# Biases written two groups at a time into three PSUM banks, and the last tile of each odd group normalised on ScalarE, in a graph network's node stage

## The chip, the cores and the metric

One core of a Trainium2 chip runs one program. The metric is the device time of one execution in microseconds (us), median of the runs shown. A core has a matrix engine (TensorE, PE in the profile, its weight loads PEld), a vector engine (VectorE, DVE), an activation engine (ScalarE, ACT), a general engine (GpSimd, POOL) and an engine that only issues transfers here (SyncE, SP). They run in parallel, each in its own program order, and meet at semaphores.

## The reference

50,000 nodes and 50,000 edges with 128 features each go through two graph layers. Only the first step of layer 0 is touched:

```
h = maximum(layernorm(x), 0)                     # per row of 128, eps 1e-5
transf = h @ W_node + b_node                     # [50000, 128]
msgs = norm * relu(transf[senders] + edges @ W_edge + b_edge)
agg = segment_sum(msgs, receivers) + relu(transf + root_emb) / receiver_degree
x = x + relu(agg)                                # then layer 1, a mean-like sum and [h, agg] @ weight
```

All is float32. The receivers are sorted; the senders are random, so their rows of transf are gathered from DRAM.

## The kernel before, in words

Rows are padded to 392 tiles of 128, and four tiles (T = 4) make one of 98 groups (GROUPS). The kernel runs in four stages: histograms of the senders (to about 108 us), the **node stage** (about 112 to 310 us), layer 0 (to about 843 us) and layer 1. The node stage writes `table0`, a row of transf and one scale per node, which layer 0 gathers; it starts only when all of table0 has landed.

In each engine the stage is a loop of units. In unit u an engine does each step for the group u minus the step's lag; `grp(i, u, lag)` gives it. For one group g the steps and lags are:

- SP, lag 0 (`load_nodes`, L558): load x into `xb`, eight buffers. It waits until the rows of group g - 8 are normalised (`n_h` at g - 7), and for the load four groups earlier.
- DVE, lag 0 (L865): statistics of four tiles, `bn_stats`; lag 1 (L853) `bn_aggr`; lag 2, `rs` = 1/sd (L850) and `nb` = -mean/sd (L857), which raises `n_coef`. `rs` and `nb` have four slots, so this waits for `n_h`. Lag 5 (L875): DVE copies the scale column into `ya`, once the write of table0 four groups earlier has landed (`t0_out`). Every second or third unit it also does a step of other preparation (`order_checks`, `run_lengths`, `choices`).
- ACT, lag 1 (L1301): sd = sqrt(var + eps); then lag 6 (L1308): copy the finished PSUM bank into `ya`, raising `n_evac`; then lag 4 (L1316): `hT` = relu of the transposed rows; then (L1323) issue the DMA of `ya` to table0.
- POOL, in its own loop (L641): h = x * rs + nb for four tiles, raising `n_h`.
- PE, lag 3 (L1109): transpose the four tiles of `h` into bank 4 or 5. It waits for `n_h`, and for the `hT` of the group two before (`n_hT`). Lag 5: `affine` (L1132, L1137), the bias and the four products with `wn`, into bank 6 or 7. Each product is two matmuls in the profile.

The bias is a matmul too, of `ones3` (3 x 128, bf16) with `bias4` (3 x 512, bf16), as the bias is held in three bf16 parts. It writes a whole bank of four tiles, and the products add to it:

```
mm(out_bank[:, :], ones3[:, :], bias4[:, b, :, :].rearrange("k j f -> k (j f)"),
   start=True, stop=False, skip_group_check=True)
for j in range(T):
    for rows, w in pairs:
        ins = mm(out_bank[:, j * D:(j + 1) * D], rows[:, j * P:(j + 1) * P], w, ...)
```

So PE repeats four transposes, one bias, eight product matmuls. Bank 2 holds a histogram that DVE has read before its loop begins (`deg_sum`). Layer 0 and layer 1 have their own steps, with the same helper in layer 0 for the edges (L1132, L1137), L1172 for sums over one-hot picks, L1250 and L1252 for transposes, L1412 for the normalisation on ACT with the functions Identity and Sqrt in one loop.

Of the kernel before, what the change touches and what calls it, by code (L numbers as in the profile page):

```python
# [12 lines left out]
P = 128  # L13
D = 128
NODES = 50000
T = 4
GROUPS = -(-NODES // (P * T))
# [19 lines left out]
def gnn_kernel(nc: bass.Bass, x, edgeT, srcT, dstT, dst_cur, dst_next, dst_first, group_tile_in, tile_no_in,  # L37
# [4 lines left out]
    ACT = mybir.ActivationFunctionType  # L42
# [17 lines left out]
    with ctx:  # L60
# [3 lines left out]
        def sem(name):  # L64
# [127 lines left out]
        bank = [banks[:, i, :] for i in range(8)]  # L192

        names = """consts_in idx_in order_in started_rdy chosen_rdy rel_psum rel_used bias_rdy setup ones_rdy a_psum a_rdy order_chain wide_rdy runs_in runs_rdy runs_psum idx_rdy bad_psum flag_rdy tables_rdy deg_sum deg_sqrt
            hot_rdy sign_rdy clamp_rdy sign_hot clamp_hot hist_done x_in0 x_in1 x_in2 x_in3 n_bn n_stats n_sd n_rs n_coef n_h n_tp n_hT n_mm
            n_evac n_col t0_out0 t0_out1 t0_out2 t0_out3
            g_in0 g_in1 g_in2 g_in3 e_in0 e_in1 e_in2 e_in3 y_in0 y_in1 y_in2 y_in3 xl_in0 xl_in1 xl_in2
            xl_in3 emm_done sum_rdy msg_rdy pick_rdy seg_done l_scale q_rdy v_rdy x1_rdy l_bn l_stats l_sd l_rs
# [33 lines left out]
        def ring_places_of(u, lag, j):  # L232

            place = eighth(u, lag) * T + j
            return (place, RING + place) if place < SPAN - 1 else (place,)

        def edge_bank(slot):

# [286 lines left out]
        @block.sync  # L525
        def _(sp):
            for dst, src in ((src_i, srcT), (iota, iota_in), (first_i, dst_first), (tile_base, tile_base_in)):
                sp.dma_start(dst[:, :], src).then_inc(S["idx_in"], 16)
            for dst, src in ((dst_i, dstT), (ident, ident_in), (wn, w_node), (we, w_edge),
                             (b_rows, b_out)):  # L530
                sp.dma_start(dst[:, :], src).then_inc(S["consts_in"], 16)
            sp.dma_start(w1[:, :, :], w_out.rearrange("(k p) f -> p k f", p=P)).then_inc(S["consts_in"], 16)
            for r in range(3):
                for k, b in enumerate((b_node, b_edge, root)):
                    sp.dma_start(brow[r:r + 1, k, :], b).then_inc(S["consts_in"], 16)
            for dst, src in ((before, before_in), (group_tile, group_tile_in), (cur_i, dst_cur),
                             (next_i, dst_next)):
                sp.dma_start(dst[:, :], src).then_inc(S["order_in"], 16)
            sp.dma_start(tile_no[:, :, :], tile_no_in).then_inc(S["order_in"], 16)
            sp.dma_start(dst_rows_i[:, :, :], dst_rows_in).then_inc(S["order_in"], 16)  # L540
            dst_lines = dst_rows_in.rearrange("r c e -> r (c e)")
            for rows, part, source in (
                    (slice(0, K98), slice(HALO, HALO + 4 * P), dst_lines),
                    (slice(1, K98), slice(0, HALO), dst_lines[0:K98 - 1, 4 * P - HALO:]),
                    (slice(0, 1), slice(0, HALO), dst_lines[K98 - 1:K98, 4 * P - HALO:]),
                    (slice(0, K98 - 1), slice(HALO + 4 * P, HALO + 4 * P + 2), dst_lines[1:K98, 0:2]),
                    (slice(K98 - 1, K98), slice(HALO + 4 * P, HALO + 4 * P + 2), dst_lines[0:1, 0:2])):
                sp.dma_start(run_ids[rows, part], source).then_inc(S["runs_in"], 16)

            def load_nodes(i, u):  # L550
                g = grp(i, u, 0)
                if g:
                    g, slot, r = g

                    need(sp, S["n_h"], g - 7)

                    need(sp, S[f"x_in{slot}"], 16 * r)
                    sp.dma_start(xb[:, eighth(u, 0), :, :], rows4(x, g)).then_inc(S[f"x_in{slot}"], 16)  # L558

            rounds(sp, load_nodes, 0)  # L560


            for k in range(4):
                sp.wait_ge(S[f"t0_out{k}"], 16 * LAPS[k])

            bad_n = flag_of(sp)
            with sp.If(bad_n > 0):
                general_loads(sp, 0)

            def load_layer0(i, u):  # L570
                g = grp(i, u, 0)
                if g:
                    g, slot, r = g

                    need(sp, S["emm_done"], g - 3)
                    sp.dma_start(edge[:, slot, :], edgeT[:, bass.ds(g * (T * P), T * P)]).then_inc(
                        S[f"e_in{slot}"], 16)
                n = grp(i, u, 3)
                if n:
                    n, slot, r = n  # L580

                    need(sp, S["q_rdy"], n - 3)
                    sp.dma_start(flat(ya[:, slot, :, :]), own_rows(sp, bad_n, n)).then_inc(S[f"y_in{slot}"], 16)
                n = grp(i, u, 4)
                if n:
                    n, slot, r = n

                    need(sp, S["x1_rdy"], n - 3)
                    sp.dma_start(xb[:, slot, :, :], rows4(x, n)).then_inc(S[f"xl_in{slot}"], 16)


            sp.wait_ge(S["n_h"], GROUPS)
            rounds(sp, load_layer0, 4)


            for k in range(4):
                sp.wait_ge(S[f"x1_out{k}"], 16 * LAPS[k])
                sp.wait_ge(S[f"t1_out{k}"], 16 * LAPS[k])

            with sp.If(bad_n > 0):  # L600
                general_loads(sp, 1)

            def load_layer1(i, u):
                g = grp(i, u, 0)
                if g:
                    g, slot, r = g

                    need(sp, S["o_y"], g - 7)

                    need(sp, S[f"xx_in{slot}"], 16 * r)  # L610
                    sp.dma_start(flat(xb[:, eighth(u, 0), :, :]), runs4(x1_dram, g)).then_inc(S[f"xx_in{slot}"], 16)


            sp.wait_ge(S["x1_rdy"], GROUPS)
            rounds(sp, load_layer1, 0)
# [3 lines left out]
        def _(pool):  # L619
# [16 lines left out]
            for g in range(GROUPS):  # L636
                slot = g % 4
                pool.wait_ge(S["n_coef"], g + 1)
                need(pool, S["n_tp"], g - 3)
                for j in range(T):  # L640
                    ins = G.tensor_scalar(h[:, slot, j, :], xb[:, g % 8, j, :], rs[:, slot, j:j + 1],  # L641
                                          nb[:, slot, j:j + 1], ALU.mult, ALU.add)
                ins.then_inc(S["n_h"], 1)
# [35 lines left out]
        def _(dve):  # L679
# [160 lines left out]
            def node_step(i, u):  # L840
# [4 lines left out]
                if b:  # L845
                    m, mslot, mr = b

                    dve.wait_ge(S["n_sd"], m + 1)
                    need(dve, S["n_h"], m - 3)
                    V.reciprocal(rs[:, mslot, :], sd[:, mslot, :]).then_inc(S["n_rs"], 1)  # L850
                if a:
                    for j in range(T):
# [222 lines left out]
        def _(pe):  # L1075
# [25 lines left out]
            def node_step(i, u):  # L1101
                g = grp(i, u, 3)
                if g:
                    g, slot, r = g

                    pe.wait_ge(S["n_h"], g + 1)
                    need(pe, S["n_hT"], g - 1)
                    for j in range(T):
                        ins = nc.tensor.transpose(bank[4 + slot % 2][:, j * P:(j + 1) * P], h[:, slot, j, :],  # L1109
                                                  ident[:, :])  # L1110
                    ins.then_inc(S["n_tp"], 1)
                g = grp(i, u, 5)
                if g:
                    g, slot, r = g

                    pe.wait_ge(S["n_hT"], g + 1)
                    need(pe, S["n_evac"], g - 1)
                    affine(bank[6 + slot % 2], 0, [(hT[:, slot % 2, :], wn[:, :])], S["n_mm"])
                if i * U + u == 42:
                    pe.wait_ge(S["bad_psum"], 1)  # L1120
                    mm(bank[1][:, 0:1], ones[:, :], bad[:, 4:5], start=True, stop=True).then_inc(S["bad_psum"], 1)
                if i * U + u == 64:
                    pe.wait_ge(S["runs_rdy"], 1)
                    for c in range(4):
                        ins = nc.tensor.transpose(bank[3][:, c * K98:(c + 1) * K98], run_len[:, c * P:(c + 1) * P],
                                                  ident[0:K98, 0:K98])
                    ins.then_inc(S["runs_psum"], 1)
# [155 lines left out]
        def _(act):  # L1283
# [12 lines left out]
            def node_step(i, u):  # L1296
# [6 lines left out]
                if g:  # L1303
                    g, slot, r = g

                    act.wait_ge(S["n_mm"], g + 1)
                    need(act, S[f"t0_out{slot}"], 16 * r)
                    A(ya[:, slot, :, 0:D], bank[6 + slot % 2][:, :].rearrange("p (j f) -> p j f", f=D),  # L1308
                      ACT.Copy).then_inc(S["n_evac"], 1)
                g = grp(i, u, 4)  # L1310
                if g:
                    g, slot, r = g
# [184 lines left out]
```

## Time and profile before

| | |
|---|---|
| median of 3 runs | 1363.8 us (1361.57 to 1364.81) |
| the profiled execution | 1367.3 us, its span 1365.5 us |
| node stage, first statistics to last evacuation | 111.9 to 310.4 us |
| busy over the span | PE 88%, DVE 85%, ACT 73%, POOL 73% |
| TensorE's granted clock over the span | 0.962 of full speed |

The times in the rows below are microseconds from the span's start, and durations in microseconds. The end of a matmul is modelled, so successive starts tell its pace better than its duration. A bracket at the end of a row is the idle time before it and what ended that. "xN" is the number of instructions merged into a row.

### The profile page before, as it was taken

How to read it: one execution, taken by the hardware profiler on the slowest of the kernel's cores; microseconds unless marked ns; L12 is line 12 of the kernel's file. 1: busy time of each engine (PE TensorE's matmuls, PEld its weight loads, DVE VectorE, ACT ScalarE, POOL GpSimd, SP SyncE). 2: the span in 40 equal slices, each digit the busy share in tenths (PEclk: the TensorE clock that was granted, in tenths of full speed). 3: DMA queues.
4: the chain of work that ended last, by engine and by line, in shares of the span. 5: the costliest groups of instructions: out<-in, count | busy, mean ns of one | idle time of the engine just before them, and what ended most of it. 6: DMA issues, size and time to landing. Idle time of an engine off the chain costs nothing.

```text
span 1365.5 us, 35309 instructions
## 1 busy us (share of the span) xinstructions
PE 1202.1 (88%) x8474; PEld 988.2 (72%) x8474; DVE 1155.4 (85%) x4633; ACT 992.0 (73%) x3437; POOL 1003.3 (73%) x1229
## 2 busy tenths in 40 slices
PE   6895999996999888888989981899999999999997
PEld 3444777774777666666666761899998989998997
DVE  8998888765999989989899985488888888888897
ACT  6883666662788888888888874477777777776776
POOL 4875999986777777777777762777777777777771
PEclk9997999998999999999999996899999999999999
DMA  4003898875999999999999994265555555555653
GB/s 133 1 1 110 275 281 267 269 235 181 290 309 314 315 316 307 320 310 316 309 315 304 309 288 156 54 161 149 164 156 161 157 159 154 162 161 147 161 162 107
DMA packets 267868, 288.27 MB, mean 211 GB/s; under 512 B 27228, under 2 KB 179655, under 8 KB 267659
## 3 DMA queue, kind: packets, MB, share of 16 engines
q1 hardware_dynamic: 148490, 131.12, 32.3%
q10 hardware_dynamic: 94080, 102.99, 21.7%
q0 software_dynamic: 25088, 51.63, 15.4%
q8 instruction: 101, 1.65, 0.5%
q14 instruction: 109, 0.88, 0.3%
HBM read 182.66 MB, written 102.96 MB: 209 GB/s over the span
## 4 chain that ended last, share of the span: by engine, by line
PE 31%; POOL 30%; issue 14%; DVE 11%; DMA 10%; ACT 2%; ACTq 0%; DVEq 0%; SPq 0%; POOLq 0%
POOL gath L621 19%; PE bank L1137 13%; PE bank L1172 11%; DMA gath<-table,src_use 7%; POOL ring L621 6%; POOL h L641 5%; DVE gath L287 4%; DMA ring<-table,src_use 2%; DVE low_hot L281 2%; PE bank L1250 2%; PE bank L1109 2%; PE bank L1252 2%; PE bank L1132 1%; DVE pick L929 1%; DVE v L981 1%
## 5 line engine op out<-in xcount | busy, mean ns | idle before, releaser
L1172 PEld LDWEIGHTS bank<-ring,pick 128*128 128x128 f32 x3344 | 408.6, 197 | 116.6 <-issue 115.4
L621 POOL DMA_INDIRECT ring<-table,src_use x392 | 375.0, 957 | 150.9 <-issue 139.9
L621 POOL DMA_INDIRECT gath<-table,src_use x392 | 379.0, 967 | 129.5 <-issue 111.9
L1172 PE MATMUL bank<-ring,pick 128*128 x3344 | 430.2, 284 | 48.8 <-DMA ring<-table,src_use 27.9
L929 DVE TENSOR_TENSOR pick<-bank,rel 128x512 f32<-128x512 f32 x418 | 267.9, 686 | 112.0 <-PE bank L1172 85.2
L1398 ACT ACTIVATE agg<-bank,scales 128x128 f32<-128x128 f32 x392 | 111.7, 368 | 136.5 <-PE bank L1172 135.8
L641 POOL TENSOR_SCALAR h<-xb,rs,nb 128x128 f32<-128x128 f32 x392 | 178.2, 469 | 24.8 <-DVE nb L857 23.2
L1338 ACT ACTIVATE q<-ya,scales 128x128 f32<-128x128 f32 x392 | 125.3, 390 | 73.9 <-DVE scales L961 65.3
L1370 ACT ACTIVATE h<-x,bi,sc 128x128 f32<-128x128 f32 x392 | 161.4, 494 | 0.6 <-ACT h L1370 0.5
L1137 PE MATMUL bank<-w,hT 128*128 128x128 f32 x784 | 156.9, 282 | 5.0 <-DVE x L1017 3.5
L1201 PE MATMUL bank<-gath,ident 128*128 128x512 f32 x196 | 108.5, 636 | 51.3 <-DMA gath<-table,src_use 51.2
L1137 PE MATMUL bank<-w,aT 128*128 128x128 f32 x784 | 151.6, 275 | 0.0
L1137 PEld LDWEIGHTS bank<-w,hT 128*128 128x128 f32 x784 | 118.6, 191 | 13.1 <-issue 9.2
L1137 PEld LDWEIGHTS bank<-w,aT 128*128 128x128 f32 x784 | 119.0, 192 | 0.0
L1425 ACT ACTIVATE junk<-x 128x128 f32<-128x128 f32 x392 | 115.9, 309 | 3.4 <-DVE x L1017 3.4
L1360 ACT ACTIVATE ring<-bank,gath 128x128 f32<-128x128 f32 x418 | 115.8, 357 | 0.0
L1137 PE MATMUL bank<-we,edge 128*128 128x128 f32 x784 | 115.2, 291 | 0.0
L1137 PE MATMUL bank<-wn,hT 128*128 128x128 f32 x784 | 115.1, 290 | 0.0
L1059 DVE SCALAR_TENSOR_TENSOR x<-x,inv,xb 128x128 f32<-128x128 f32 x392 | 111.9, 348 | 3.4
L1137 PEld LDWEIGHTS bank<-we,edge 128*128 128x128 f32 x784 | 96.4, 194 | 23.0 <-issue 23.0
L1137 PEld LDWEIGHTS bank<-wn,hT 128*128 128x128 f32 x784 | 96.3, 193 | 22.6 <-issue 22.6
L981 DVE SCALAR_TENSOR_TENSOR v<-bank,scales,q 128x128 f32<-128x128 f32 x392 | 108.2, 339 | 0.2 <-issue 0.2
(135 smaller groups left out, 2071.4 us busy)
## 6 DMA issues: line engine op xcount, KB each, us to landing
xb<-in_x SPq DMA_DIRECT2D x196, 256.0 KB, 4.8
table<-ya ACTq DMA_DIRECT2D x98, 258.0 KB, 4.2
ya<-table SPq DMA_DIRECT2D x98, 258.0 KB, 4.5
edge<-in_edgeT SPq DMA_DIRECT2D x98, 256.0 KB
x_dram<-x ACTq DMA_DIRECT2D x98, 256.0 KB
table<-h ACTq DMA_DIRECT2D x98, 256.0 KB
xb<-x_dram SPq DMA_DIRECT2D x98, 256.0 KB
out<-x ACTq DMA_DIRECT2D x98, 256.0 KB
```

The source lines that it names most:

```text
L621: pool.indirect_dma_start(out=dst, out_offset=None, in_=table, in_offset=bass.IndirectOffsetOnAxis(ap=col, axis=0)).then_inc(landed, 16)
L641: ins = G.tensor_scalar(h[:, slot, j, :], xb[:, g % 8, j, :], rs[:, slot, j:j + 1], nb[:, slot, j:j + 1], ALU.mult, ALU.add)
L929: return V.tensor_tensor(pick[:, par, first:first + size, :], count.unsqueeze(1).to_broadcast([P, size, P]), rel_flat[:, bass.ds(n * (SPAN ...
L981: ins = V.scalar_tensor_tensor(v[:, j, :], sums_out(0, slot % 2, j)[:, 0:D], scale_of(1, n, j), q[:, slot % 2, j, :], ALU.mult, ALU.add)
L1059: ins = V.scalar_tensor_tensor(x1[:, slot, j, :], x1[:, slot, j, :], inv[:, slot, j:j + 1], xb[:, eighth(u, 7), j, :], ALU.mult, ALU.add)
L1137: ins = mm(out_bank[:, j * D:(j + 1) * D], rows[:, j * P:(j + 1) * P], w, start=b is None and j == 0 and w is pairs[0][1], stop=True, skip ...
L1172: return mm(sums_out(layer, par, j), pick[:, par, k * T + j, :], ring_flat[:, k * w:][:, bass.ds(place[j], w)], start=k == 0 and j % in_ba ...
L1338: ins = A(q[:, slot % 2, j, :], ya[:, slot, j, 0:D], ACT.Relu, scale=scale_of(0, n, j))
L1360: ins = A(msgs[:, place, 0:D], edge_bank(slot)[:, j * D:(j + 1) * D], ACT.Relu, scale=gath[:, eighth(u, 1), j, D:D + 1])
L1370: ins = A(h[:, slot, j, :], x1[:, slot, j, :], ACT.Relu, bias=bi1[:, slot, j:j + 1], scale=sc1[:, slot, j:j + 1])
L1398: ins = A(agg[:, slot % 2, j, :], bank[4 + slot % 2][:, j * D:(j + 1) * D], ACT.Copy, scale=scale_of(2, n, j))
L1425: ins = A(junk[:, j, :], x1[:, slot, j, :], ACT.Square, accum_out=ss[:, slot, j:j + 1])
```

## The change

PE writes the biases of groups g and g + 1 one after the other when g is even, into the banks that `node_bank` names (6, 7 and 2 in turn), ahead of the wait for `n_hT`; for odd g it goes from the transposes straight to the products. The bias of g + 1 goes into the bank of g - 2, whose evacuation is awaited. On odd groups POOL normalises three tiles and ACT the fourth, between its evacuation and its `hT`, with the function Identity; it raises `n_h_last`. PE, DVE and SP wait for that semaphore as well where they waited for `n_h`.

```diff
+        def node_bank(g):
+            return bank[(6, 7, 2)[g % 3]]
...
                     need(sp, S["n_h"], g - 7)
+                    need(sp, S["n_h_last"], (g - 7) // 2)
...
             sp.wait_ge(S["n_h"], GROUPS)
+            sp.wait_ge(S["n_h_last"], GROUPS // 2)
...
-                for j in range(T):
+                for j in range(T - g % 2):
                     ins = G.tensor_scalar(h[:, slot, j, :], xb[:, g % 8, j, :], rs[:, slot, j:j + 1],
...
                     need(dve, S["n_h"], m - 3)
+                    need(dve, S["n_h_last"], (m - 3) // 2)
                     V.reciprocal(rs[:, mslot, :], sd[:, mslot, :]).then_inc(S["n_rs"], 1)
...
                     pe.wait_ge(S["n_h"], g + 1)
+                    if g % 2:
+                        pe.wait_ge(S["n_h_last"], g // 2 + 1)
                     need(pe, S["n_hT"], g - 1)
...
+                    if g % 2 == 0:
+                        need(pe, S["n_evac"], g - 1)
+                        if g == 2:
+                            pe.wait_ge(S["deg_sum"], 1)
+                        for k in range(2):
+                            mm(node_bank(g + k)[:, :], ones3[:, :],
+                               bias4[:, 0, :, :].rearrange("k j f -> k (j f)"),
+                               start=True, stop=False, skip_group_check=True)
                     pe.wait_ge(S["n_hT"], g + 1)
-                    need(pe, S["n_evac"], g - 1)
-                    affine(bank[6 + slot % 2], 0, [(hT[:, slot % 2, :], wn[:, :])], S["n_mm"])
+                    for j in range(T):
+                        ins = mm(node_bank(g)[:, j * D:(j + 1) * D], hT[:, slot % 2, j * P:(j + 1) * P], wn[:, :],
+                                 start=False, stop=True, skip_group_check=True)
+                    ins.then_inc(S["n_mm"], 1)
...
-                    A(ya[:, slot, :, 0:D], bank[6 + slot % 2][:, :].rearrange("p (j f) -> p j f", f=D),
+                    A(ya[:, slot, :, 0:D], node_bank(g)[:, :].rearrange("p (j f) -> p j f", f=D),
                       ACT.Copy).then_inc(S["n_evac"], 1)
+                g = grp(i, u, 2)
+                if g and g[0] % 2:
+                    g, slot, r = g
+                    act.wait_ge(S["n_coef"], g + 1)
+                    need(act, S["n_tp"], g - 3)
+                    A(h[:, slot, T - 1, :], xb[:, g % 8, T - 1, :], ACT.Identity, bias=nb[:, slot, T - 1:T],
+                      scale=rs[:, slot, T - 1:T]).then_inc(S["n_h_last"], 1)
```

## Rows read from the trace of the kernel before

**Rows 1.** The page: span, and busy time, share and instructions of each engine

```profile
span 1365.5 us, 35309 instructions
PE 1202.1 (88%) x8474; PEld 988.2 (72%) x8474; DVE 1155.4 (85%) x4633; ACT 992.0 (73%) x3437; POOL 1003.3 (73%) x1229
```

**Rows 2.** Timeline, PE: the node stage's transposes of groups 5 and 97

```profile
128.21 0.60 PE L1109 MATMUL bank<-ident,h 128*128 128x128 f32 x4
...
304.93 0.60 PE L1109 MATMUL bank<-ident,h 128*128 128x128 f32 x4
```

**Rows 3.** Busy time by stretch: length, engines (instructions), clock, DMA share, GB/s

```profile
128.30:304.90 176.60, 172.37 (x1203) 134.13 (x1202) 141.18 (x1027) 120.59 (x274) 165.77 (x364) 1.00 0.86 264
...
150.00:170.00 20.00, 20.00 (x141) 15.51 (x140) 16.32 (x120) 14.34 (x33) 19.44 (x44) 1.00 0.94 286
210.00:230.00 20.00, 17.78 (x122) 13.26 (x120) 17.26 (x112) 12.35 (x29) 18.24 (x37) 1.00 0.82 251
...
550.00:600.00 50.00, 42.97 (x262) 32.61 (x261) 45.06 (x207) 40.91 (x140) 37.99 (x40) 0.97 0.99 315
```

**Rows 4.** Timeline, PE: one period of the node stage without a wait

```profile
149.66 0.60 PE L1109 MATMUL bank<-ident,h 128*128 128x128 f32 x4
150.19 0.38 PE L1132 MATMUL bank<-bias,ones 3*128 3x512 bf16 x1
150.51 1.16 PE L1137 MATMUL bank<-wn,hT 128*128 128x128 f32 x8
151.50 0.60 PE L1109 MATMUL bank<-ident,h 128*128 128x128 f32 x4
```

**Rows 5.** Waits from 128.2 to 305 us: total, times, longest

```profile
ACT ya L1308 <- PE bank L1137: 42.0, 75, 1.3
DVE ya L875 <- DMA table<-ya: 22.1, 27, 2.7
ACT sd L1301 <- DVE mv L853: 9.7, 14, 1.6
POOL h L641 <- DVE nb L857: 8.8, 11, 2.7
```

**Rows 6.** Timeline, PE: products, transposes and one-hot sums of layer 1

```profile
995.23 0.39 PE L1137 MATMUL bank<-w,aT 128*128 128x128 f32 x2
995.46 0.39 PE L1137 MATMUL bank<-w,hT 128*128 128x128 f32 x2
...
996.59 0.27 PE L1250 MATMUL bank<-ident,h 128*128 128x128 f32 x1
996.70 0.27 PE L1252 MATMUL bank<-ident,agg 128*128 128x128 f32 x1
996.84 2.05 PE L1172 MATMUL bank<-ring,pick 128*128 x16
```

**Rows 7.** Timeline, PE: 24 bf16 products with nothing between them

```profile
310.53 4.14 PE L1153 MATMUL bank<-ring,dst_rows 98*128 98x392 bf16 x24 [0.78 <-ACT ya L1308]
```

**Rows 8.** Timeline, POOL: the first six groups, back to back

```profile
114.50 10.31 POOL L641 TENSOR_SCALAR h<-xb,rs,nb 128x128 f32<-128x128 f32 x24 [13.80 <-DVE nb L857]
```

**Rows 9.** Timeline, ACT: one period of the node stage; two evacuations catching up

```profile
142.38 0.58 ACT L1308 ACTIVATE ya<-bank 128x512 f32<-128x512 f32 x1
...
143.76 0.58 ACT L1308 ACTIVATE ya<-bank 128x512 f32<-128x512 f32 x1
...
149.86 0.60 ACT L1308 ACTIVATE ya<-bank 128x512 f32<-128x512 f32 x1 [0.53 <-PE bank L1137]
150.35 0.59 ACT L1316 ACTIVATE hT<-bank 128x512 f32<-128x512 f32 x1
150.49 0.34 ACTq L1323 DMA_DIRECT2D table<-ya  x1
```

**Rows 10.** Timeline, ACT in layer 1: normalising two tiles, and the next operation

```profile
1005.42 0.89 ACT L1412 ACTIVATE h<-xb,nb,rstd 128x128 f32<-128x128 f32 x2
1006.19 0.31 ACT L1425 ACTIVATE junk<-x 128x128 f32<-128x128 f32 x1
```

**Rows 11.** The page: DMA issues, KB each and us from issue to landing

```profile
xb<-in_x SPq DMA_DIRECT2D x196, 256.0 KB, 4.8
table<-ya ACTq DMA_DIRECT2D x98, 258.0 KB, 4.2
```

**Rows 12.** Timeline: column copy, coefficients, normalisation and transposes after a late write

```profile
141.15 0.17 DVE L875 COPY ya<-c_send 128x4 f32<-128x4 f32 x1 [2.71 <-DMA table<-ya]
...
144.08 0.66 PE L1109 MATMUL bank<-ident,h 128*128 128x128 f32 x4 [0.97 <-POOL h L641]
```

More of the change, by code:

```diff
@@ L194, in gnn_kernel @@
         names = """consts_in idx_in order_in started_rdy chosen_rdy rel_psum rel_used bias_rdy setup ones_rdy a_psum a_rdy order_chain wide_rdy runs_in runs_rdy runs_psum idx_rdy bad_psum flag_rdy tables_rdy deg_sum deg_sqrt
-            hot_rdy sign_rdy clamp_rdy sign_hot clamp_hot hist_done x_in0 x_in1 x_in2 x_in3 n_bn n_stats n_sd n_rs n_coef n_h n_tp n_hT n_mm
+            hot_rdy sign_rdy clamp_rdy sign_hot clamp_hot hist_done x_in0 x_in1 x_in2 x_in3 n_bn n_stats n_sd n_rs n_coef n_h n_h_last n_tp n_hT n_mm
             n_evac n_col t0_out0 t0_out1 t0_out2 t0_out3
```

## The prediction, on record before the result

> **What bounds the kernel now.** I read the page first, to see that no engine fills the span (PE is the busiest, 88%) [rows 1], then the stage that the change touches. From the transposes of group 5 to those of group 97, 92 groups pass in 304.93 - 128.21 = 176.7 us, 1.921 us per group [rows 2]. In that stretch PE is busy 172.4 of 176.6 us, POOL 165.8, DVE 141.2, ACT 120.6, at the full clock, and the transfers fill 0.86 of the DMA engines [rows 3]. So PE is the first suspect, POOL the second, DMA the third.
>
> The timeline shows PE's own period. Without a wait the sequence of four transposes, one bias and eight product matmuls repeats after 151.50 - 149.66 = 1.84 us [rows 4]. The remaining 1.921 - 1.84 = 0.08 us per group, 7.4 us in all, are interruptions. The waits tell where they come from: DVE waits 22.1 us for writes of table0, in front of its column copy, and behind it sd on ACT (9.7 us) and the normalisation on POOL (8.8 us) are late [rows 5]. ACT's 42.0 us on PE confirm that ACT follows PE. Between interruptions PE sets the pace.
>
> **What a bias costs.** Transposes follow each other every 0.11 us (996.59 to 996.70), product matmuls every 0.11 us (a pair of two from 995.23 to 995.46, so 0.23 for two), and the first matmul after a float32 transpose comes 0.14 us later [rows 6]. The mean of the product pace over the period's rows is (1.16 - 0.28)/7 = 0.126, as one step there is longer. At the undisturbed pace four transposes and eight products would take 12 x 0.11 = 1.33 us. The period is 1.84, so a bias between them costs 0.51 us, far over its streaming: it starts 0.20 us after the last transpose (last start 149.66 + 0.60 - 0.27 = 149.99), products start 0.32 us after it, and they lose 0.10 at their first step [rows 4].
>
> What a second bias right behind the first costs, no row shows. The nearest is a run of 24 bf16 matmuls of 392 columns: (4.14 - 0.33)/23 = 0.166 us each, 0.33 being the duration of one [rows 7]. By columns, 512 cost 0.166 x 512/392 = 0.22 us. The ends are 0.22 and 0.51, a full lone bias; nothing lets it be under 0.22, as the columns must stream. I take 0.22, as that row has the same type and no other kind of matmul between.
>
> Here a rule speaks against the change. The rows show that the turns between transposes, bias and products are not hidden (0.20 and 0.32 us, rows 4). The Trainium skill (TensorE: Matmul & The Clock Gate, Step-by-step: what each phase is for) says that PE pulls weight loads ahead of running matmuls, so that the next weights load while this matmul runs. If that held at these turns, a lone bias would cost about its streaming and pairing would give nothing on PE; the trace disagrees at these turns, and I go by it.
>
> **The change, part by part, per pair of groups.**
> - PE now: 2 x 1.84 = 3.68. Removed: one lone bias, 0.51. Added: a second bias in a row, 0.22. Left: 3.39, or 1.695 per group. The even unit takes 1.84 + 0.22 = 2.06, the odd one 1.84 - 0.51 = 1.33. PE's extra wait instruction on odd groups is cleared in its queue ahead of the matmuls, as the present ones are; I cost it at nothing, and if it were exposed it would show as a gap ahead of the odd transposes.
> - ACT's chain. The transposes wait for the hT of two groups before, issued behind an evacuation, which waits for the products. In the period, evacuation 149.86, hT 150.35 with 0.59 ends at 150.94 [rows 9], and PE's next transposes start at 151.50, their weights some 0.11 earlier: 0.45 of slack. In a unit of 1.33 that slack is 0.45 - 0.51 = -0.06, so the short unit is stretched by 0.06 to 0.12. In the long unit the Identity lies ahead of hT. Its price is from layer 1, where two such instructions occupy ACT from 1005.42 to 1006.19, 0.385 each [rows 10]; slack 0.45 + 0.22 - 0.39 = 0.28, enough. The pair is then about 3.48, 1.74 per group. ACT as a whole can do a unit in 143.76 - 142.38 = 1.38 [rows 9], 2.76 + 0.39 = 3.15 per pair, under 3.48.
> - POOL: six groups take 10.31 us, 0.43 per tile, 1.72 per group [rows 8]. With seven tiles per pair it needs 3.0. This alone wins nothing while PE takes 3.68, but at 3.48 the full eight tiles (3.44) would leave no slack to catch up after a late coefficient. The Identity's wait for n_coef costs nothing: the coefficients come right behind the bn_aggr that ACT's sd of the same unit has already awaited, and an evacuation lies between. If DVE is late, evacuation, Identity and hT queue up behind, and PE waits for hT.
> - Bank 2 and the waits of DVE and SP for n_h_last: the fourth tile is done about when POOL's are, with a slack of two groups; nothing. No DMA is added or moved past another; the writes of table0 stay behind hT, so those of odd groups are issued 0.39 later. The column copy that awaits a write has slack. From a write's issue (150.49, rows 9) to the transposes of eight groups later, five periods after 149.66, are 8.4 us at 1.84 and about 8.0 at 1.74. Needed are 4.2 for landing [rows 11] and 144.08 - 141.15 = 2.9 from copy to transposes [rows 12], 7.1. The slack falls from 1.3 to 0.9 us, 0.5 behind an Identity.
>
> **What is late next: DMA.** A group moves 256.0 + 258.0 KB [rows 11], 526,000 bytes. In the stretch without interruption the share was 0.94 at 286 GB/s, in the interrupted one 0.82 at 251, so a full share is 304 to 306 GB/s, and a group costs at least 1.73 us. Layer 0 holds a share of 0.99 [rows 3], so 1.75 can be reached. This is the floor now, just beside PE's and ACT's 1.74. The Trainium skill (DMA: Bandwidth & Descriptors, Specifications) gives an HBM limit of 358 GB/s per core; by it, an estimate, a group would take 1.47 us and DMA would not bind. No stretch read here reaches it.
>
> **Sum.** With two floors at 1.74 and 1.75 and part of the interruptions left (fewer from POOL, more from writes that land late in fuller queues), I take 0.05 above the floor, 1.80 per group, a DMA share of 0.96. This is 92 x (1.921 - 1.80) = 11.1 us, and 0.4 for the groups at both ends. The layers behind start when table0 has landed and move up as they are. The profiled execution of 1367.3 us (span 1365.5) would become 1355.8; it lies 3.5 above the median, so I take the saving from 1363.8: **1352.3 us**. Bounds of the unknown costs: mean 1.75 gives 1347.7, mean 1.86 gives 1357.8.
>
> **The rivals.**
> - No interruptions at all, the mean at 1.75: 1363.8 - 16.1 = 1347.7. For it: POOL gains slack. Against: DVE's waits for writes, which a fuller DMA does not shorten.
> - The second bias isn't overlapped and costs 0.385, its duration in [rows 4]: the pair takes 3.56, 1.78, and with the old 0.08 of interruptions 1.86: 1357.8. Against: rows 7.
> - DMA holds its mean share of 0.86 whatever PE does, as writes only land later: nothing gained, 1363.8. For: the slack above. Against: 0.94 over 20 us, and 0.99 in layer 0 [rows 3]. This is also what the change would give if a lone bias were no cost at all.
> - **Slower.** The Identity sits ahead of hT in ACT's order. If DVE's coefficients are regularly late, its 0.385 is fully exposed on PE in every pair, 49 x 0.385 = 18.9 us, against 49 x 0.29 = 14.2 of bias saved: 1363.8 + 4.7 = 1368.5. It decides once more than 0.29 per pair is exposed. Against: 0.28 of slack in the long unit.
>
> **How the numbers follow.** Forecast 0.52, no interruptions 0.17, second bias dear 0.15, DMA cap 0.10, slower 0.06. About 0.2% (2.7 us) is what a measurement of this kernel can tell from no change. Faster by more: 0.52 + 0.17 + 0.15 = 0.84; within: 0.10; slower: 0.06. The range from 1346.5 to 1360 takes in the first three cases, and leaves out the other two.
>
> **What would show it.** PE's rows should alternate: transposes, two biases 0.22 apart, products; then transposes and products 0.11 to 0.14 apart. Units without a wait: 2.06 and 1.33 to 1.45. POOL busy near 1.5 per group, DMA share 0.94 to 0.98 in the stage, the mean per group near 1.80. It is wrong if the biases start 0.4 apart, if waits of PE for hT exceed 0.12 per pair, or if DVE's wait for table0 grows well past 22 us and the mean stays at 1.9.

## The result and the profile after

The changed kernel takes 1356.34 us, median of 5 runs (1353.96 to 1361.87), beside 1363.8 before; the ratio is 0.9959, with a 95% interval of 0.9943 to 0.9974. That is 5.6 us less by the ratio, 3.5 to 7.8. Run a second time beside other runs of before, the same kernel gave 0.9946 (0.9927 to 0.9965), 7.4 us. The forecast was 11.5 us. The change made the kernel faster, in the stage that was forecast, but by half to two thirds of what was forecast.

The profiled execution took 1358.2 us, its span 1356.3. PE's timeline answers to [rows 4]:

```profile
147.90 0.60 PE L1131 MATMUL bank<-bias,ones 3*128 3x512 bf16 x2
148.43 1.16 PE L1136 MATMUL bank<-wn,hT 128*128 128x128 f32 x8
149.43 0.60 PE L1118 MATMUL bank<-ident,h 128*128 128x128 f32 x4
149.87 1.06 PE L1136 MATMUL bank<-wn,hT 128*128 128x128 f32 x8
150.86 0.63 PE L1118 MATMUL bank<-ident,h 128*128 128x128 f32 x4
151.42 0.60 PE L1131 MATMUL bank<-bias,ones 3*128 3x512 bf16 x2
151.95 1.16 PE L1136 MATMUL bank<-wn,hT 128*128 128x128 f32 x8
152.95 0.60 PE L1118 MATMUL bank<-ident,h 128*128 128x128 f32 x4
```

One pair of groups takes 152.95 - 149.43 = 3.52 us (forecast 3.48): the odd unit 150.86 - 149.43 = 1.43, the even one 152.95 - 150.86 = 2.09. In the row of two biases the second starts 0.60 - 0.37 = 0.23 us after the first (0.37 is the duration of the second), against 0.22 forecast. On the odd group products follow the last transpose (149.43 + 0.60 - 0.27 = 149.76) after 0.11. The products of the odd unit then take 0.99 to the next transposes, where eight steps of 0.11 are 0.89: here PE waits 0.10 for hT. ACT shows it, one pair later:

```profile
153.15 0.60 ACT L1328 ACTIVATE ya<-bank 128x512 f32<-128x512 f32 x1 [0.54 <-PE bank L1136]
153.64 0.59 ACT L1344 ACTIVATE hT<-bank 128x512 f32<-128x512 f32 x1
```

hT ends at 154.23, and the transposes start at 154.38, behind their weight load.

The stage as a whole, from group 5 to group 97, answers to [rows 2]; then the busy times (columns as in rows 3) and the waits, as [rows 5]:

```profile
128.33 0.60 PE L1118 MATMUL bank<-ident,h 128*128 128x128 f32 x4
...
298.43 0.38 PE L1118 MATMUL bank<-ident,h 128*128 128x128 f32 x2
```

```profile
128.00:300.00 172.00, 167.74 (x1220) 134.56 (x1219) 143.94 (x1031) 137.19 (x323) 147.75 (x318) 0.98 0.88 273
150.00:170.00 20.00, 19.77 (x146) 15.53 (x145) 16.54 (x118) 16.36 (x40) 17.36 (x39) 1.00 0.96 293
```

```profile
ACT ya L1328 <- PE bank L1136: 28.4, 48, 2.2
POOL h L647 <- DVE nb L864: 19.0, 29, 1.6
...
DVE ya L882 <- DMA table<-ya: 17.4, 22, 1.7
```

(298.43 - 128.33)/92 = 1.849 us per group, against 1.921 before and 1.80 forecast. Without interruptions it would be 3.52/2 = 1.76; the other 0.089 per group, 8.2 us, are interruptions, no less than the 7.4 us before. DVE still waits 17.4 us for writes of table0 (22.1 before), and POOL, with its work cut, now waits 19.0 us for DVE's coefficients where it waited 8.8. The largest interruption:

```profile
210.63 0.17 DVE L882 COPY ya<-c_send 128x4 f32<-128x4 f32 x1 [1.21 <-DMA table<-ya]
...
212.21 2.01 DVE L820 TENSOR_TENSOR_SCAN aT<-agg,ones 98x895 f32<-98x895 f32 x1
...
212.26 2.22 POOL L647 TENSOR_SCALAR h<-xb,rs,nb 128x128 f32<-128x128 f32 x1
...
214.98 0.66 PE L1118 MATMUL bank<-ident,h 128*128 128x128 f32 x4 [1.94 <-POOL h L647]
...
216.49 2.08 PE L1136 MATMUL bank<-wn,hT 128*128 128x128 f32 x8
```

```profile
215.00:220.00 5.00, 5.00 (x22) 4.02 (x23) 3.65 (x27) 2.73 (x7) 4.83 (x10) 0.56 0.60 179
```

DVE waits 1.21 us for a write and in its next unit runs the one scan of `run_lengths` for 2.01 us. Beside the scan POOL's tile takes 2.22 us, where the median tile of the stage takes 0.45, and POOL's next tile starts at 214.46, behind the scan's end. The waiting transposes need that tile and the next one: PE stands idle for 1.94 us. At 0.44 per tile the four tiles since 211.40 would have been done at 213.2, so most of this idle time is the one slow tile. Then eight products take 2.08 us instead of 1.16: the granted clock is 0.56 from 215 to 220, so mostly the lower level of 1.2 GHz. In the profile before, the same scan had a slow tile beside it and made PE idle too, for 1.34 us, and the clock stayed at 1.00:

```profile
216.28 2.01 DVE L814 TENSOR_TENSOR_SCAN aT<-agg,ones 98x895 f32<-98x895 f32 x1
216.32 2.24 POOL L641 TENSOR_SCALAR h<-xb,rs,nb 128x128 f32<-128x128 f32 x1
...
219.49 0.66 PE L1109 MATMUL bank<-ident,h 128*128 128x128 f32 x4 [1.34 <-POOL h L641]
```

### The profile page after: what moved, and what is told of

Its sections match the earlier page's. It is cut to its first block, busy times and chain, and to the rows that moved or that the text cites. A ratio compares the mean times of both kernels' runs of the same rounds, so it can differ in the third digit from the quotient of the medians.

```text
span 1356.3 us, 35355 instructions
## 1 busy us (share of the span) xinstructions
PE 1190.0 (88%) x8474; PEld 981.3 (72%) x8474; DVE 1156.3 (85%) x4633; ACT 1008.1 (74%) x3486; POOL 983.8 (73%) x1180
## 4 chain that ended last, share of the span: by engine, by line
POOL 31%; PE 27%; issue 15%; DVE 14%; DMA 10%; ACT 2%; DVEq 0%; ACTq 0%; POOLq 0%; SPq 0%
POOL gath L627 17%; PE bank L1192 9%; POOL ring L627 9%; PE bank L1157 8%; DMA gath<-table,src_use 7%; POOL h L647 6%; DVE gath L291 4%; PE bank L1136 4%; DVE low_hot L285 2%; DMA ring<-table,src_use 2%; PE bank L1118 2%; PE bank L1270 2%; PE bank L1272 2%; DVE v L988 1%; DVE pick L936 1%
## 5 line engine op out<-in xcount | busy, mean ns | idle before, releaser
L1192 PEld LDWEIGHTS bank<-ring,pick 128*128 128x128 f32 x3344 | 402.0, 194 | 117.9 <-issue 117.5
L1192 PE MATMUL bank<-ring,pick 128*128 x3344 | 422.0, 280 | 51.5 <-DMA ring<-table,src_use 29.1
L647 POOL TENSOR_SCALAR h<-xb,rs,nb 128x128 f32<-128x128 f32 x343 | 158.9, 478 | 37.0 <-DVE nb L864 34.7
L1221 PE MATMUL bank<-gath,ident 128*128 128x512 f32 x196 | 111.7, 653 | 52.3 <-DMA gath<-table,src_use 51.5
L1136 PE MATMUL bank<-wn,hT 128*128 128x128 f32 x784 | 111.9, 287 | 0.0
```

The source lines that it names most:

```text
L1136: ins = mm(node_bank(g)[:, j * D:(j + 1) * D], hT[:, slot % 2, j * P:(j + 1) * P], wn[:, :], start=False, stop=True, skip_group_check=True)
L1192: return mm(sums_out(layer, par, j), pick[:, par, k * T + j, :], ring_flat[:, k * w:][:, bass.ds(place[j], w)], start=k == 0 and j % in_ba ...
```

## The experiments

Twelve runs, all beside runs of the kernel before. Each mean per group comes from the transposes of groups 5 and 97 in its one profile. The ratios are the better comparison: the median of the kernel before was 1362.3 to 1364.4 us from one set of runs to the next.

| kernel | median us | ratio (95%) | mean per group |
|---|---|---|---|
| before, three profiles | 1363.8 | 1 | 1.921, 1.928, 1.884 |
| changed, two profiles | 1356.3, 1356.0 | 0.9959, 0.9946 | 1.849, 1.837 |
| biases in pairs alone | 1360.91 | 0.9980 (0.9969 to 0.9991) | 1.851 |
| ScalarE's tile alone | 1362.03 | 0.9988 (0.9977 to 0.9998) | 1.879 |
| changed, scan in pieces | 1355.8 | 0.9935 (0.9921 to 0.9949) | 1.823 |
| changed, 8 staging slots | 1354.61 | 0.9928 (0.9914 to 0.9942) | 1.775 |
| changed, both | 1352.6 | 0.9914 (0.9894 to 0.9935) | 1.764 |
| both, hT first | 1351.94 | 0.9922 (0.9901 to 0.9943) | 1.768 |
| both, hT first, longer runs of x | 1351.77 | 0.9917 (0.9894 to 0.9940) | 1.753 |
| before, 8 staging slots | 1360.72 | 0.9988 (0.9974 to 1.0002) | 1.865 |
| pairs and 8 slots, no ScalarE tile | 1358.33 | 0.9975 (0.9962 to 0.9987) | 1.848 |

**The two parts alone.** First ScalarE's part undone:

```diff
-                for j in range(T - g % 2):
+                for j in range(T):
...
-                    A(h[:, slot, T - 1, :], xb[:, g % 8, T - 1, :], ACT.Identity, ...)
...
```

> The changed kernel with its ScalarE part undone: PE writes two biases at once into three banks, but GpSimd normalises all four tiles. Theory A (PE's pair of units is 3.52 us in the changed profile, GpSimd needs 3.44 us for eight tiles): the mean per group is 0.04 to 0.06 us longer than the change's 1.849, some 1.90, as GpSimd has no slack to catch up after a late coefficient; 1359 to 1361 us, about 2 us of the gain is left. Rival B (GpSimd was never a limit, the ScalarE tile is idle work): same as the changed kernel, 1355 to 1357 us.

Then PE's part undone:

```diff
-                    if g % 2 == 0:
...
-                        for k in range(2):
-                            mm(node_bank(g + k)[:, :], ones3[:, :], ...)
...
+                    affine(bank[6 + slot % 2], 0, [(hT[:, slot % 2, :], wn[:, :])], S["n_mm"])
```

> The changed kernel with its PE part undone: one bias per group ahead of its own products, two banks, while ScalarE normalises the last tile of every odd group. Theory A (PE's period of 1.84 us is the pace): within 1.5 us of the kernel before, 1362 to 1365 us, gaining at most what GpSimd's slack saves of the interruptions. Rival C (ScalarE ahead of hT costs PE time): slower than before by up to 4.7 us, 1366 to 1368 us.

Measured: 1360.91 and 1362.03 us, both in theory A's ranges. By the ratios the parts give 2.7 and 1.6 us, together 4.3, less than the 5.6 and 7.4 of the whole. The intervals don't tell whether the whole is more than the sum. ScalarE's tile alone costs no time, so rival C falls. Theory A's mean for the biases alone, some 1.90, was missed: it is 1.851, hardly over the change's 1.849 and 1.837. It is what POOL needs there: busy 167.97 us for 364 tiles from 128 to 300 us, 0.461 per tile, it takes 1.85 for four.

**The scan in pieces.**

```diff
-                    checked(V.tensor_tensor_scan(run_rank[:, 0:size - 1], ..., 1.0, ALU.mult, ALU.add))
+                    a = (step - 2) * (size // 4)
+                    b = min(a + size // 4, size - 1)
+                    checked(V.tensor_tensor_scan(run_rank[:, a:b], ...,
+                                                 run_rank[:, a - 1:a] if a else 1.0, ALU.mult, ALU.add))
...
-                if 50 <= at < 59 and at % 3 == 0:
+                if 51 <= at < 65 and at % 2 == 1:
```

PE's use of the result moves from unit 64 to 72.

> The changed kernel with VectorE's one scan of 2.0 us (and the compare of 1.1 us before it) cut into four and two pieces, one every second unit, same values. Theory A (the gain was given back in interruptions, the largest of which is this scan right behind a late write: PE idle 1.9 us, then at half the clock for some 5 us, 5.1 us lost over groups 52 to 55): no half clock in the node stage, 4 to 5 us below the changed kernel, 1351 to 1352.5 us. Rival D (the DMA engines set the stage's mean and such a loss would be made up or lost elsewhere): less than 1.5 us below it, 1355 to 1357 us.

1355.8 us: theory A missed, by 3 us. The half clock is gone and the mean is 1.823. The medians differ by 0.5 us or less; by the ratios the gain over the changed kernel is 3.3 or 1.5 us, with intervals that overlap, so a gain isn't shown. The changed kernel run again:

> The changed kernel itself, on the chip and beside the runs of before that the other kernels of this call share. Both theories: 1355 to 1357 us. What is asked of its profile: theory A says that the half clock of groups 52 to 55 depends on how late the write of table0 is at VectorE's scan, so the mean per group may lie anywhere from 1.81 (no half clock) to 1.85.

Its second profile has no half clock in the node stage and a mean of 1.837, and its median is the same, 1356.02. So the half clock was one form of the interruptions, in one execution, and not their cause. The scan itself delays POOL each time: in the ten profiles with the scan in one piece, the tile beside its 2.01 us takes 2.21 to 2.32 us, and beside pieces of 0.61 to 0.70 us tiles take 0.81 to 0.88. The time agrees with what rival D expected; the next kernels say more of its reason.

**Eight staging slots.** The rows on their way to table0 are kept in `gath`, eight deep, and DVE's column copy and ACT's evacuation wait for the write eight groups back; ACT waits for the write four back only when it issues.

```diff
-                    need(dve, S[f"t0_out{mslot}"], 16 * mr)
+                    need(dve, S[f"t0_out{mslot}"], 16 * (mr - 1))
...
-                    V.tensor_copy(ya[:, mslot, :, D], c_send[:, m * T:m * T + T])
+                    V.tensor_copy(gath[:, eighth(u, 5), :, D], c_send[:, m * T:m * T + T])
...
+                    need(act, S[f"t0_out{slot}"], 16 * r)
                     act.dma_start(runs4(table0, g), ...)
```

> The changed kernel with eight staging slots instead of four for the rows on their way to table0 (in memory that layer 0's gathers use later), so that VectorE's column copy waits for the write eight groups back. Theory A (late writes start the interruptions): VectorE's waits for table0, 17 us in the changed profile, are gone, and the mean falls by 0.03 to 0.05 us per group, 3 to 5 us: 1351.5 to 1353.5 us. Rival D (the DMA engines set the mean): the wait moves to the loads of x or to ScalarE's issue, and the time stays at 1355 to 1357 us.

> The changed kernel with both edits, eight staging slots and the scan in pieces. Theory A (interruptions were all that stood above PE's 1.76): mean at most 1.78 per group, no wait of PE over 1 us, and a time at or up to 1 us below that of the eight slots alone: 1353 to 1354.5 us. Rival D (DMA sets the mean): no lower than 1.775 whatever is taken away.

With eight slots the mean falls to 1.775, a larger fall than expected, and the median to 1354.61, 1.1 us above the top of the range. The ratio's interval, 0.9914 to 0.9942, lies just below the changed kernel's first (0.9943 to 0.9974) and overlaps its second (0.9927 to 0.9965). Transposes of groups 5 and 97:

```profile
128.14 0.38 PE L1118 MATMUL bank<-ident,h 128*128 128x128 f32 x2
...
291.42 0.38 PE L1118 MATMUL bank<-ident,h 128*128 128x128 f32 x2
```

The waits from 128 to 300 us hold no wait of DVE for a write any more, where there were 17.4 us:

```profile
POOL h L647 <- DVE nb L864: 12.0, 39, 1.1
POOL gath L627 <- DMA table<-gath: 9.6, 1, 9.6
```

(The second row is layer 0's start.) Interruptions fall from 8.2 and 7.1 us to 1.4, and the one wait of PE over 0.25 us that is left, 1.06, again comes behind the scan. With the scan in pieces as well, the mean is 1.764, 0.4 us over PE's own pace, and no such wait is left. The median is 1352.6, 0.4 us below the expected range; the runs, 1349.42 to 1353.6, hardly meet those of the changed kernel beside them (1353.36 to 1360.56), but the ratio's interval overlaps those of each edit alone. So the late writes, with the scan behind them, were what interrupted PE in the changed kernel.

**Is DMA or hT the floor now?** ScalarE's evacuation and its tile move behind hT (lag 4 in the code); then x is also loaded in longer runs. Those put other rows of x into each tile, so this last kernel's output is not the reference's, while the bytes moved and the work are the same.

```diff
-                    A(ya[:, slot, :, 0:D], node_bank(g)[:, :].rearrange("p (j f) -> p j f", f=D),
-                      ACT.Copy).then_inc(S["n_evac"], 1)
...
-                    A(h[:, slot, T - 1, :], xb[:, g % 8, T - 1, :], ACT.Identity, ...)
                 g = grp(i, u, 4)
...
+                    A(gath[:, eighth(u, 6), :, 0:D], node_bank(g)[:, :].rearrange("p (j f) -> p j f", f=D),
+                      ACT.Copy).then_inc(S["n_evac"], 1)
...
+                    A(h[:, slot, T - 1, :], xb[:, g % 8, T - 1, :], ACT.Identity, ...)
...
-                    sp.dma_start(xb[:, eighth(u, 0), :, :], rows4(x, g))
+                    sp.dma_start(flat(xb[:, eighth(u, 0), :, :]), runs4(x, g))
```

> As the kernel with both edits, and ScalarE writes hT ahead of the evacuation and the Identity, so that PE's transposes no longer wait for it (0.10 us per pair in the changed profile, in the short unit). Theory A: the pair falls from 3.52 to 3.42 us, the mean from about 1.775 to 1.72 to 1.74, up to 4 us less: 1349.5 to 1352 us. Rival D: the loads and writes fill the DMA engines at 1.73 to 1.75 us per group, so the mean stays at or above 1.75 and DMA's share reaches 0.97.

> The same as the one with hT first, but x is loaded in runs of 2,048 bytes per partition instead of 512, which gives the tiles other rows (the output is then not the reference's; the amount of data and of work is the same). It makes a group's transfers cheaper by some 0.2 us of the 16 engines' time. Theory A (DMA is no limit at this pace): the same mean as with 512-byte rows, within 0.01. Rival D: the mean falls by 0.02 or more, as the DMA floor is gone.

Medians of 1351.94 and 1351.77 us against 1352.6, the same within the intervals. The first is just inside theory A's range, but its mean of 1.768 is not the 1.72 to 1.74 that A wanted, and nothing shows of the up to 4 us. The stretch from 128 to 290 us, of the kernel with both edits, with hT first, and with longer runs:

```profile
128.00:290.00 162.00, 161.81 (x1202) 130.14 (x1202) 145.64 (x1033) 135.45 (x321) 146.89 (x317) 1.00 0.93 288
```

```profile
128.00:290.00 162.00, 160.72 (x1198) 129.82 (x1198) 144.91 (x1034) 136.39 (x320) 147.36 (x318) 1.00 0.95 289
```

```profile
128.00:290.00 162.00, 161.62 (x1210) 131.00 (x1209) 146.20 (x1037) 138.00 (x322) 147.07 (x318) 1.00 0.89 290
```

The share of the DMA engines goes from 0.95 to 0.89 with the longer runs, and the rate stays at 289 to 290 GB/s. The mean is 1.753, a fall of 0.015: theory A allowed 0.01 and rival D wanted 0.02, so by the mean alone neither is settled. The units settle more. In both kernels the median long unit is 2.12 and the median short one 1.36, so the cheaper transfers change nothing in the pace between interruptions. There rival D falls. Transfers are near their limit all the same: with 512-byte runs the share is 0.98 to 1.00 in four of the five stretches of 20 us from 150 to 250.

With hT first the short unit falls to 1.36, but the long one mostly lies between 2.06 and 2.19. From the timeline of the kernel with hT first:

```profile
230.89 0.61 PE L1123 MATMUL bank<-ident,h 128*128 128x128 f32 x4
...
232.49 0.49 ACT L1348 ACTIVATE h<-xb,nb,rs 128x128 f32<-128x128 f32 x1
...
233.08 0.63 PE L1123 MATMUL bank<-ident,h 128*128 128x128 f32 x4
...
234.44 0.38 PE L1123 MATMUL bank<-ident,h 128*128 128x128 f32 x2
```

2.19 and 1.36 make 3.55, no less than 3.52. What holds the long unit is ScalarE's tile, which now comes last in ACT's order: it ends at 232.49 + 0.49 = 232.98, and the transposes of that odd group start 0.10 us later. From 130 to 289 us the transposes behind a long unit start 0.09 to 0.11 us after the end of the tile in 35 of 44 cases; in the kernel with both edits, where the tile stood ahead of hT, they start 1.01 us after it or later.

**What ScalarE's tile is worth, and the kernel before with eight slots.** These use edits already shown.

> Two biases at once and eight staging slots, with GpSimd normalising all tiles. Theory A (the ScalarE tile is worth only what it lets GpSimd catch up after late coefficients, as GpSimd needs 3.44 us and PE 3.52 per pair): without late writes the mean is within 0.03 of that with the ScalarE tile (1.775), 1354.5 to 1357 us. Rival F (GpSimd's slower tiles beside VectorE's work make it the bound): mean 1.83 or more, over 1358 us.

> The kernel before with eight staging slots for table0's rows. Theory A (late writes are what interrupts PE, in both kernels): the mean per group falls from 1.92 to near PE's 1.84, no more than 1.5 us of interruptions, 4 to 6 us saved, 1358 to 1360 us. Rival E (the kernel before has slack enough at its slower pace, its interruptions come from VectorE's extra steps alone): within 1.5 us of before.

Pairs and eight slots without ScalarE's tile give 1358.33 us and a mean of 1.848, where the same with the tile has 1.775: rival F is right, and theory A's price of GpSimd was wrong. By the ratios the two are 0.9975 and 0.9928, with intervals apart. Without ScalarE's tile the eight slots bring nothing: 0.9980 with four slots, 0.9975 with eight.

```profile
128.00:300.00 172.00, 167.12 (x1221) 132.37 (x1219) 144.68 (x1035) 121.81 (x277) 169.18 (x364) 1.00 0.87 272
```

POOL is busy 169.2 of 172 us, 0.465 per tile, 3.72 for eight, over PE's 3.52. The kernel before gains 1.6 us by the ratio from eight slots, with an interval that just holds 1: less than theory A's 4 to 6, and not told apart from rival E. Its mean is 1.865, where its POOL needs 4 x 167.91/364 = 1.845 (busy 167.91 us for 364 tiles from 128 to 300).

**The kernel before, profiled again.**

> The kernel before itself, for a second profiled execution. Theory G (the execution that was profiled ahead of the prediction, 3.5 us above its median, had more interruptions in the node stage than most, so that less was to be gained in a median one): a mean per group of 1.87 to 1.90 instead of 1.921. Rival: 1.92 again, and the 3.5 us lie in the layers behind.

> A third profiled execution of the kernel before, to see how far its node stage varies: theory G as above, 1.87 to 1.90 us per group; the rival 1.92.

1367.83 us with a mean of 1.928, and 1362.49 us with 1.884. In the second, transposes of groups 5 and 97:

```profile
127.16 0.38 PE L1109 MATMUL bank<-ident,h 128*128 128x128 f32 x2
...
300.48 0.38 PE L1109 MATMUL bank<-ident,h 128*128 128x128 f32 x2
```

Theory G holds for one of the two. The mean varies by 0.044, 4 us over 92 groups, and in these three profiles the two executions well above the median of 1363.8 are those with 1.92 and more. The difference lies in the node stage alone: from the end of the last evacuation to the end of the span the three executions take 1055.1, 1055.2 and 1054.8 us. Three executions are few, but they fit a median one nearer to 1.89.

## Why the prediction was wrong in size

**PE's pair of groups: right.** 3.52 measured, 3.48 forecast; the second bias 0.23 against 0.22, transposes to products 0.11, hT exposed in the short unit by 0.10 against 0.06 to 0.12. The 0.04 left are 1.8 us over the stage. The turns at a bias are as long as before: it starts 0.20 us after the last transpose (150.86 + 0.63 - 0.27 = 151.22 to 151.42). The rule of the Trainium skill (TensorE: Matmul & The Clock Gate, Step-by-step: what each phase is for), that weight loads are pulled ahead of running matmuls, fits the 0.11 from transposes to products and again not the turns around a bias.

**The interruptions: a term of the sum that failed.** "I take 0.05 above the floor" of 1.75 left 0.04 per group above the measured pace of 1.76, 3.7 us. There were 8.2 and 7.1 us in the two profiles, 4.5 and 3.4 more. The argument was that POOL's slack would absorb part of them. But they start with DVE waiting for the write four groups back, and sd, evacuation and hT on ACT wait for DVE as well as POOL does; slack on POOL alone does not help. In the largest, POOL's slack was spent on one tile of 2.22 us beside the scan, a cost that no term of the sum had. The prediction had read the wait for writes in [rows 5] and computed its slack as 0.9 us, but from the median landing of 4.2 us (and by its own figures the slack is 149.66 + 5 x 1.74 - 150.49 - 7.1 = 0.8). In the profile before, the landings run from 2.2 to 6.6 us, and 8.4 - 2.9 = 5.5 were to spare; in the profile after they run up to 6.0, and 5.0 were. Eight slots, which take the wait away, bring the mean to 1.775.

**The baseline: the other term, and at least as large.** The saving was worked out from a profiled execution with 1.921 us per group and then taken whole from a median 3.5 us lower. The three executions of the kernel before differ in the node stage alone, so those 3.5 us were most likely interruptions there, and could not be saved twice. Against 1.884, the changed kernel's 1.849 and 1.837 are 3.2 and 4.3 us. These two executions lie above their own medians as well, by 1.9 (1358.2) and 3.2 us (1359.27), so a median one may well have fewer interruptions than they show. An estimate of the shares: the forecast missed the ratio's 5.6 us by 5.9 and the second ratio's 7.4 by 4.1; 3.5 of it is the baseline, and 2.4 or 0.6 is left for the interruptions of a median execution. The excess of 4.5 and 3.4 us in the profiles, less their 1.9 and 3.2 us above the median, is 2.6 and 0.2.

**DMA as the floor: not what was waited for.** The share was 0.96 in an undisturbed stretch, as forecast, but the kernel with longer runs has the same rate at 0.89, and eight slots with the scan in pieces reach 1.764, beside PE's own 1.76. No kernel here went below 1.753, so whether a floor at 1.73 to 1.75 would hold a faster PE isn't shown.

**GpSimd: mispriced without harm.** 3.44 for eight tiles came from the first six groups [rows 8]. In the stage before, [rows 3] give 165.77/364 = 0.455 per tile, 3.64, already over a pair of 3.48. ScalarE's tile is thus not just slack: without it GpSimd is the bound, with four slots (1.851) and with eight (1.848). As both parts were in the change, the sum did not suffer.

**The rivals.** None of them happened: the second bias was not dear, the time did not stay or rise, and interruptions did not vanish. The half clock, which one of the two profiles had, stood in none of them.

What stays open is what the layers behind give back. From the end of the last evacuation to the end they take 1055.1, 1055.2 and 1054.8 us in the three profiles before, 1053.1 and 1056.1 in the two of the changed kernel, and 1056.5 with eight slots, whose stage ends 14 us earlier than in the first profile before while the median fell by 9.8. Over all fourteen profiles it is 1052.3 to 1057.9. A single profile can't tell whether this follows the kernel or the execution.

## What to carry to other kernels

An average above an engine's own period is the sum of what interrupts it: name the wait that starts each interruption, and follow it on every engine behind it, before crediting slack on one of them. Compute the slack of a wait for a transfer from the longest landings, not from the median one. Work out a saving from a profiled execution only against that execution; where it lies above the median, ask whether the excess is what the change removes. Price an instruction from the stretch where its neighbours are busy, not from the stage's start.

## What the runs showed of the hardware

Unexpected was how much one engine's pace hangs on what runs beside it. POOL's normalisation of one tile takes 0.43 us in the first six groups [rows 8] and 0.465 on average in the stage of the kernel with pairs and eight slots. Beside DVE's TENSOR_TENSOR_SCAN of 2.01 us the same tile takes 2.21 to 2.32 us, in every profile that has the scan in one piece; beside pieces of 0.61 to 0.70 us it takes 0.81 to 0.88. So a tile that meets the scan ends 0.2 to 0.3 us behind it. That VectorE's shorter operations make up the difference between 0.43 and 0.465 was not tested.

The clock fell to its lower level after PE had been idle for 1.94 us behind the scan, and two bias matmuls with their eight products were then at half pace (0.99 instead of 0.60 us, 2.08 instead of 1.16). After an idle time of 1.34 us at the same scan, in the profile before, it did not fall, nor after 1.82 us at 194.53 in the second profile of the changed kernel, where it is 1.00 from 190 to 200.
